# Graph attention layer on one core: another order of VectorE's and ScalarE's work in the first steps of block 0, and later sums

**Profile.** The page is one execution under the profiler, slowest core; times in us unless marked ns, Lnnn a source line. Parts: engine busy times, 40 slices in busy tenths (PEclk is TensorE's granted clock), DMA queues, the critical chain, the costliest instruction groups (busy, mean ns, idle before and its releaser), DMA issues.

```text
span 1496.2 us, 25761 instructions
## 1 busy us (share of the span) xinstructions
PE 1477.8 (99%) x6603; PEld 1224.6 (82%) x6603; DVE 1413.3 (94%) x1950; ACT 1363.4 (91%) x1899; POOL 1308.0 (87%) x568
## 2 busy tenths in 40 slices
PE   6999999999999999999999999999999999999998
PEld 5878888888888888888888888888888888888887
DVE  7879999999999999999999999999999999999996
ACT  7979989899889998899988998899988999889985
POOL 2569988899988999899998999889998999989995
PEclk9999999999999999999999999999999999999999
DMA  9367666565855577555765558556775557655682
GB/s 321 121 255 259 236 246 249 199 207 199 210 198 196 198 208 211 188 201 205 200 204 203 202 198 214 191 196 198 209 210 194 202 204 198 209 187 197 200 219 87
DMA packets 119581, 307.83 MB, mean 206 GB/s; under 512 B 34144, under 2 KB 52832, under 8 KB 119408
## 3 DMA queue, kind: packets, MB, share of 16 engines
q1 hardware_dynamic: 90112, 299.65, 57.7%
q0 software_dynamic: 29152, 7.37, 5.8%
q10 hardware_dynamic: 272, 0.26, 0.1%
HBM read 290.46 MB, written 25.20 MB: 211 GB/s over the span
## 4 chain that ended last, share of the span: by engine, by line
PE 98%; DVE 1%; DMA 1%; issue 0%; ACT 0%; DVEq 0%
PE psum L1107 31%; PE psum L1113 31%; PE psum L1109 31%; PE psum L1041 3%; PE psum L1031 1%; DMA x_sb<-x 1%; DVE stats L658 0%; PE psum L1063 0%; PE psum L1175 0%; DVE ring L793 0%; DVE ring L932 0%; DVE r_buf L798 0%; DVE ring L713 0%; PE psum L1149 0%; PE psum L1167 0%
## 5 line engine op out<-in xcount | busy, mean ns | idle before, releaser
L419 POOL TENSOR_TENSOR p_lo<-ring,p_hi 128x1024 fp32r<-128x1024 f32 x512 | 1246.2, 2488 | 124.4 <-ACT p_hi L562 116.6
L1107 PE MATMUL psum<-p_hi,node_hi 128*128 128x512 f32 x2048 | 798.6, 390 | 0.3 <-DVE ring L753 0.3
L1109 PE MATMUL psum<-p_hi,node_lo 128*128 128x512 f32 x2048 | 797.4, 389 | 0.0
L540 ACT ACTIVATE psum<-r_buf,neg_f,f 128x512 f32<-128x512 f32 x1022 | 753.3, 766 | 38.6 <-DVE ring L807 38.0
L807 DVE SCALAR_TENSOR_TENSOR ring<-psum,f,ring 128x512 f32<-128x512 f32 x1022 | 719.4, 746 | 48.6 <-ACT psum L540 36.0
L824 DVE TENSOR_TENSOR psum<-psum,ring 128x1024 f32<-128x1024 f32 x504 | 616.0, 1222 | 0.1
L562 ACT ACTIVATE p_hi<-ring 128x1024 fp32r<-128x1024 f32 x511 | 538.9, 1055 | 63.1 <-PE psum L1113 60.9
L1113 PE MATMUL psum<-p_lo,node_hi 128*128 128x512 f32 x2048 | 552.8, 389 | 1.6 <-POOL p_lo L419 1.6
L1113 PEld LDWEIGHTS psum<-p_lo,node_hi 128*128 128x128 f32 x2048 | 384.7, 188 | 82.0 <-POOL p_lo L419 2.1
L1107 PEld LDWEIGHTS psum<-p_hi,node_hi 128*128 128x128 f32 x2048 | 384.9, 188 | 80.9 <-issue 0.8
L1109 PEld LDWEIGHTS psum<-p_hi,node_lo 128*128 128x128 f32 x2048 | 384.9, 188 | 79.4
(11 more groups left out here) (93 smaller groups left out, 209.2 us busy)
## 6 DMA issues: line engine op xcount, KB each, us to landing
ring<-adj_t SPq DMA_DIRECT2D x256, 1024.0 KB, 4.7
x_sb<-x SPq DMA_DIRECT2D x16, 512.0 KB, 5.7
out<-ring SPq DMA_DIRECT2D x16, 512.0 KB, 3.0
out<-acc POOLq DMA_DIRECT2D x28, 256.0 KB, 4.5
r_buf<-r_rows SPq DMA_DIRECT2D x7, 512.0 KB, 5.5
ring<-x_plus_hw SPq DMA_DIRECT2D x1, 1024.0 KB, 5.2
out<-ring SPq DMA_DIRECT2D x3, 256.0 KB, 2.2
r_buf<-a SPq DMA_DIRECT2D x1, 256.0 KB, 3.8
```

Of the source, the lines that this page charges most:

```text
L419: nc.gpsimd.tensor_tensor(p_lo[:, k % LS, :], ring_f[:, k, :], p_hi[:, k % HS, :].bitcast(F32), ALU.subtract).then_inc(p_lo_ready, 1)
L540: nc.scalar.activation(psum[:, W0 + half, :], r_buf[:, row, half * 512:(half + 1) * 512], ACT.Relu, bias=neg_f1[:, bass.ts(jt, 1)], scale= ...
L1107: nc.tensor.matmul(psum[:, bank, :], node_hi[:, jt, features(bank)], p_hi[:, jt % HS, columns(bank)], start=(jt == 0), stop=False)
L1109: nc.tensor.matmul(psum[:, bank, :], node_lo[:, jt, features(bank)], p_hi[:, jt % HS, columns(bank)], start=False, stop=False)
```

**Starting point.**

| | before |
|---|---|
| median of 3 runs | 1497.96 us (1497.64 to 1498.18) |
| the profiled execution's own time | 1497.93 us |
| its span | 1496.2 us |
| TensorE busy | 1477.8 us (99%) |
| VectorE, ScalarE, GpSimd busy | 1413.3, 1363.4, 1308.0 us |
| TensorE in the chain that ended last | 98% of the span |
| start of steps 2, 3 and 4 on TensorE | 98.73, 101.45, 104.17 us |
| start of VectorE's masks of steps 2, 3, 4 | 94.53, 96.98, 99.42 us |

**Task.**

```python
# x (8192, 256) f32, adj (8192, 8192) int32 of 0 and 1, W (256, 256), a (512, 1)
h0 = jnp.maximum(_layernorm(x, axis=-1), 0.0)
h = h0 @ W
s1 = h @ a[:256, 0]
s2 = h @ a[256:, 0]
e = jax.nn.leaky_relu(s1[:, None] + s2[None, :], negative_slope=0.01)
e = jnp.where(adj > 0, e, jnp.float32(-9000000000000000.0))
out = x + h + jax.nn.softmax(e, axis=1) @ h0
```

**Change tried.** In block 0, steps 0 and 1 get their high parts (ScalarE), low parts (GpSimd) and products (TensorE) by halves of 512 rows, and TensorE does the high products of all four banks before the low ones. The weights of steps 1 to 3 are read from the PSUM banks of r, too, and the copy of r to SBUF comes after the mask of step 3. VectorE takes the last group's x + h right behind the mask of step 0. The running sum starts behind the mask of step 4 and stays four steps behind; at steps 12, 24 and 36 one more addition is made, so that it ends one step behind. The four small reductions to `fold` move from steps 4 to 7 into the first stage. The eight copies of x + h come with every second refill of the second half of block 0, not with one in four of the whole block.

```diff
--- before.py
+++ after.py
...
@@ -312,13 +313,15 @@
                     else:
                         sp.wait_ge(w_ready, b * (T * IH))
                     load_row(b + 1, slot)
-                with sp.Fori(1, Q) as q:
+                with sp.Fori(1, Q // 2 if first else Q) as q:
                     for u in range(U // 2):
                         refill_at(b, q, u)
-                        if first and u == 1:
-                            keep_xh(q)
                 if first:
-                    keep_xh(0)
+                    with sp.Fori(0, Q // 2) as q:
+                        for u in range(U // 2):
+                            refill_at(b, q + Q // 2, u)
+                            if u % 2 == 1:
+                                keep_xh(q * 2 + u // 2)
 
             def refill_at(b, q, u):
                 n = b * T + q * U + 2 * u
@@ -411,6 +414,15 @@
                 if last:
                     done.then_inc(lo_ready, 1)
 
+            def first_lows(step):
+
+                for half in range(IH):
+                    columns = slice(half * 512, (half + 1) * 512)
+                    pool.wait_ge(half_hi_ready if half == 0 else p_hi_ready, step + 1)
+                    nc.gpsimd.tensor_tensor(p_lo[:, step, columns], ring_f[:, step, columns],
+                                            p_hi[:, step, columns].bitcast(F32), ALU.subtract)\
+                        .then_inc(half_lo_ready if half == 0 else p_lo_ready, 1)
+
             def low(step, k, free=True):
 
                 pool.wait_ge(p_hi_ready, step + 1)
@@ -430,7 +442,10 @@
                 for k in range(U):
                     if first and k == LS - 1:
                         pool.wait_ge(last_h_ready, PG)
-                    low(b * T + k, k, not first or k >= LS)
+                    if first and k < 2:
+                        first_lows(k)
+                    else:
+                        low(b * T + k, k, not first or k >= LS)
                 if first:
                     for half in range(2):
                         for k in range(U):
@@ -541,21 +556,24 @@
                                          bias=neg_f1[:, bass.ts(jt, 1)], scale=f2[:, bass.ts(jt, 1)])\
                         .then_inc(w_ready, 1)
 
-            def first_weights():
-
-                for half in range(IH):
+            def first_weights(step, half):
+
+                if step == 0:
                     act.wait_ge(r_ready, 2 + half)
-                    nc.scalar.activation(psum[:, W0 + half, :], psum[:, S0 + half, :], ACT.Relu, bias=neg_f1[:, 0:1],
-                                         scale=f2[:, 0:1]).then_inc(w_ready, 1)
-
-            def high(step, k, free=True, first=False):
-
-                if first:
-                    act.wait_ge(t_ready[0], 1)
-                    nc.scalar.activation(p_hi[:, 0, 0:512], ring_f[:, 0, 0:512], ACT.Relu).then_inc(half_hi_ready, 1)
-                    act.wait_ge(t_ready[1], 1)
-                    nc.scalar.activation(p_hi[:, 0, 512:IB], ring_f[:, 0, 512:IB], ACT.Relu).then_inc(p_hi_ready, 1)
-                    return
+                else:
+                    act.wait_ge(t_ready[half], step)
+                nc.scalar.activation(psum[:, W0 + half, :], psum[:, S0 + half, :], ACT.Relu,
+                                     bias=neg_f1[:, step:step + 1], scale=f2[:, step:step + 1]).then_inc(w_ready, 1)
+
+            def first_highs(step, half):
+
+                columns = slice(half * 512, (half + 1) * 512)
+                act.wait_ge(t_ready[half], step + 1)
+                nc.scalar.activation(p_hi[:, step, columns], ring_f[:, step, columns], ACT.Relu)\
+                    .then_inc(half_hi_ready if half == 0 else p_hi_ready, 1)
+
+            def high(step, k, free=True):
+
                 act.wait_ge(t_ready[1], step + 1)
                 if free:
                     act.wait_ge(step_done, step - (HS - 1))
@@ -574,16 +592,27 @@
 
             def block_of_rows(b, row, first=False, last=False):
                 if first:
-                    first_weights()
-                for k in range(U):
+                    for half in range(IH):
+                        first_weights(0, half)
+                    for half in range(IH):
+                        first_highs(0, half)
+                    for half in range(IH):
+                        first_weights(1, half)
+                    first_weights(2, 0)
+                    for half in range(IH):
+                        first_highs(1, half)
+                    first_weights(2, 1)
+                    for half in range(IH):
+                        first_weights(3, half)
+                    high(2, 2, False)
+                    high(3, 3, False)
+
+                    act.wait_ge(r_copied, IH)
+                    weights(4, 4, row)
+                for k in range(4 if first else 0, U):
                     n = b * T + k
-                    if first and k == 0:
-                        high(0, 0, first=True)
-
-                        act.wait_ge(r_copied, IH)
                     weights(n + 1, k + 1, row)
-                    if not (first and k == 0):
-                        high(n, k, not first or k >= HS)
+                    high(n, k, not first or k >= HS)
                 if not first:
                     act.wait_ge(denom_ready, 2 * b)
                     with act.Fori(1, 1 + NC // U) as q:
@@ -755,6 +784,14 @@
                                         x_sb[:, T - G + PG * pair:T - G + PG * (pair + 1), :],
                                         ALU.add).then_inc(h_used, 1)
 
+            def folds(first):
+
+                dve.wait_ge(ident_ready, 2)
+                for q in range(first, first + 2):
+                    nc.vector.tensor_reduce(fold[:, q * SQ:(q + 1) * SQ],
+                                            ident[:, :].rearrange("p (q b) -> p b q", b=SQ), AX_X, ALU.add)\
+                        .then_inc(fold_ready, 1)
+
             for s in range(XS):
                 group(s, s, loaded=32)
             with dve.Fori(1, NI - 1) as i:
@@ -762,6 +799,8 @@
                     group(i * XS + s, s, 16 * i, 16 * (i + 2))
             for s in range(XS - 1):
                 group((NI - 1) * XS + s, s, 16 * (NI - 1), ahead=XS - 1 - s)
+                if s > 0:
+                    folds(2 * (s - 1))
             dve.wait_ge(last_s_ready, 1)
             nc.vector.tensor_copy(s_cols[:, T - G:T, :], last_s).then_inc(s_ready, 1)
             dve.wait_ge(s_ready, (NG - 1) * PG + 1)
@@ -793,6 +832,9 @@
                     nc.vector.scalar_tensor_tensor(out=ring_f[:, 0, columns], in0=psum[:, W0 + half, :],
                                                    scalar=f1[:, 0:1], in1=ring[:, 0, columns], op0=ALU.add,
                                                    op1=ALU.min).then_inc(t_ready[half], 1)
+            def copy_r():
+
+                dve.wait_ge(w_ready, 4 * IH)
                 for half in range(IH):
                     columns = slice(half * 512, (half + 1) * 512)
                     nc.vector.tensor_copy(r_buf[:, 0, columns], psum[:, S0 + half, :]).then_inc(r_copied, 1)
@@ -881,27 +923,42 @@
                         first_masked()
                     else:
                         masked(n, k, k, 16 * (b * Q + 1))
-                    if first and k == 1:
-                        take_last_h(0)
-                        take_last_h(1)
-                    if k > 0:
+                    if first:
+                        if k == 0:
+                            take_last_h(0)
+                            take_last_h(1)
+                        elif k == 3:
+                            copy_r()
+                        elif k == 4:
+                            start_sum(b, 0)
+                        elif k > 4:
+                            add_to_sum(n - 4, k - 4)
+                    elif k > 0:
                         if k == 1:
                             start_sum(b, 0)
                         else:
                             add_to_sum(n - 1, k - 1)
-                    elif not first:
+                    else:
                         add_to_sum(n - 1, U - 1)
                         turn_sums(b - 1)
                     if k == 1 and not first:
                         partial_sums(b - 1)
                     if k == U - 1 and not first:
                         denominators(b - 1)
-                    if first and k >= U - NQ:
-                        q = k - (U - NQ)
-                        dve.wait_ge(ident_ready, 2)
-                        nc.vector.tensor_reduce(fold[:, q * SQ:(q + 1) * SQ],
-                                                ident[:, :].rearrange("p (q b) -> p b q", b=SQ), AX_X, ALU.add)\
-                            .then_inc(fold_ready, 1)
+                if first:
+
+                    behind = 4
+                    for n in range(U, Q // 2 * U + U):
+                        masked(n, n, n % U, 16 * (n // U + 1))
```

(38 more changed lines are left out.)

**Estimate beforehand.** TensorE was taken to bound the kernel where the change acts, with ScalarE then setting the pace; step 3 near 99.8 instead of 101.45 us gives a gain of 1.6 us, hence 1496.3 us, between 1494.5 and 1498.6.

**Effect.** The kernel needs nearly the same time, 0.13% less.

The changed kernel takes 1496.36 us (median of 22 runs, 1495.37 to 1496.85), the kernel before in the same runs 1498.24 us (1497.41 to 1499.37). The ratio is 0.9987, with a 95% interval of 0.9982 to 0.9993: 1.9 us less, a small gain that lies clear of its uncertainty. The profiled execution took 1495.37 us, with a span of 1493.7 us.

What follows compares the result with a forecast made beforehand.

Steps and rivals of the forecast that it cites:

- Where the loss lay: Block 0, steps 0 and 1: waits for p_lo (1.64 us) and x + h plus half clock lose 4.26 us, all winnable.
- The half clock as a risk: TensorE in block 0: the clock is taken to hold; another 3 us fall would take nearly all the gain.
- The chain through ScalarE: Ahead of step 2: ScalarE sets the pace, high part done about 96.4 us, step 3 near 99.8 instead of 101.45.
- TensorE stays fed behind step 3: From step 3: p_lo has 0.3 to 0.8 us to spare; VectorE needs 2.45 us a step against 2.72.
- The late refills: Block 0: sums four steps behind may release adjacency slots too late; refill lead shrinks from about 11 to 4.7 us.
- The prediction's rival: Steps 8 to 15: each pair 1.5 us late from late refills, time about 1501.5 us; no separate chance given.
- Folds and copies: Folds fall into VectorE's idle time ahead of the masks; denser x + h copies in the second half cost nothing.

**Why the prediction was right, and which step missed.**

The forecast was 1496.3 us, from a gain of 1.6 us; the kernel took 1496.36 us, and from the first product on it became 1.99 us shorter. The forecast came from adding up ScalarE's work ahead of step 2 in the changed kernel, and that part held; what it called the loss in the kernel before was not the loss.

**The main cause.** The order of work on VectorE and ScalarE ahead of step 2 is what pays. TensorE cannot pass step 2 before its low part is there, and that follows mask 2 through ScalarE and GpSimd. Before, two things delayed mask 2. ScalarE's weights of step 1 waited for VectorE's copy of r (1.28 us), and mask 1 for them (0.85 us); and x + h (1.28 us) and the first sum (1.22 us) stood on VectorE between masks 1 and 2. With the weights read from PSUM and these duties moved, mask 1 starts 0.70 us sooner and mask 2 follows it 1.06 us closer. So GpSimd starts the low part of step 2 at 6.98 instead of 8.84 us behind TensorE's first product, 1.86 us sooner; step 3 starts 1.94 us sooner, and the end comes 1.99 us sooner. With GpSimd's low parts of steps 0 and 1 whole again and TensorE's order of before, the changed kernel kept the whole gain (1402.05 us from first product to last instruction, as with the change; 1495.90 us). With 2.44 us of small reductions put between masks 1 and 2 of the changed kernel, mask 2 ended 1.06 us later, step 3 started 1.06 us later, and 1.16 of the 1.99 us were lost. In that kernel VectorE has as much to do ahead of mask 2 as before the change, and mask 1 still starts 0.7 us sooner. That this part comes from the weights that no longer wait for the copy of r is read from the traces; no run put that wait back alone.

**Where the loss lay: wrong.** This is the step that failed. The prediction put the 4.26 us that the first two steps lost down to a wait of 1.64 us for the low part of step 0, a shorter one for x + h and a stretch at half clock, and called it the loss that the change removes. With that wait filled by repeated products, in the kernel before, the clock stayed at 1.00 instead of 0.50 from 94 to 96 us and the time stayed at 1498.09 against 1498.06 us. Wait and half clock ran inside the time that step 2's low part needed anyway: it was ready at about 100.3 us and its products began at 100.54. What the prediction left out is that VectorE's duties already set the pace before the change. An idle TensorE, and a slow one, on a path that another engine's chain overtakes a step later, cost nothing.

**The half clock as a risk: not borne out.** The prediction said that a fall of the clock would take nearly all of the gain. In the profile of the changed kernel it does not fall there. A wait of the same 1.64 us was followed by half clock (1.2 of 2.4 GHz) in the kernel before and by full clock in the changed one with its halves undone, and a wait of 2.50 us was not followed by half clock either. In 50 further executions of the kernel before, the mean granted clock was 1.000 in 14 and 0.997 to 0.999 in the others, and the half clock of the profile alone lowers the mean by 0.1%: the fall does not come in every execution. By the Trainium skill, page "TensorE: Matmul & The Clock Gate", section "Part 1: The HAM clock gate (the "warmup" mystery)", the gate looks at windows that run freely, so the same kernel can meet it differently from run to run. The mean clocks of these executions agree with that; the profiles do not separate it from the products that stood around the wait.

**The chain through ScalarE: right, but sized 0.3 us too long.** The prediction took ScalarE to set the pace and let the high part of step 2 end 7.4 us behind the first product and step 3 start 10.8 us behind it; they came at 6.90 (94.43 + 1.05 - 88.58) and 10.48. ScalarE in the changed kernel, from the weights of step 1 to the high parts of steps 2 and 3:

```profile
88.92 1.41 ACT L565 ACTIVATE psum<-psum,neg_f,f 128x512 f32<-128x512 f32 x2
...
91.15 1.14 ACT L572 ACTIVATE p_hi<-ring 128x512 fp32r<-128x512 f32 x2
...
93.75 0.75 ACT L565 ACTIVATE psum<-psum,neg_f,f 128x512 f32<-128x512 f32 x1 [0.15 <-DVE ring L849]
94.43 2.00 ACT L580 ACTIVATE p_hi<-ring 128x1024 fp32r<-128x1024 f32 x2
```

The halves overlap: two of the weights took 1.41 us instead of the 1.52 added up, two of the high part 1.14 instead of 1.26. Two more terms were wrong and nearly cancelled, which is luck. The prediction counted five half-row weights ahead of the high part of step 2; there are six, two for each of the steps 1, 2 and 3. And with five of them its terms come to 6.1 us, so that 0.8 of the 6.9 us between the end of step 0's high part and the end of step 2's stood for short waits for VectorE, which were two of 0.15 us. The high part came 0.47 us sooner than added up, step 3 0.3 us: that is the difference between 1.6 and 1.94 us.

**TensorE stays fed behind step 3: right, and narrowly.** No later wait of TensorE shows in the changed kernel. The prediction estimated 0.3 to 0.8 us to spare on the low part; it was 0.5 us at step 4, 0.6 at step 13, and 0.2 at step 16, where GpSimd first makes the low part of the last group's h0 (1.3 us), which the prediction did not count. The supply holds only because the sums lag. Caught up at once behind mask 4, they opened a hole of 2.50 us at step 5, and the kernel took 1500.16 us, 1.9 us more than before the change.

**The late refills: the mechanism was there, the price was not.** With the sums four steps behind, VectorE does wait for adjacency tiles, 0.7 us in two places of block 0, the longest 0.44 us ahead of mask 12; before, there was no such wait in block 0. The prediction's rival had 1.5 us for each of four pairs. TensorE's reserve took the 0.44 us.

**Folds and copies: right that they cost nothing where they now are, but not that they are indifferent.** Put back behind masks 4 to 7, the four reductions to `fold` lengthened the stretch from the first product to the last instruction by 0.95 us, in one profile; the copies of x + h put back to one in four refills over the whole block, by 0.83 us. The medians, 1497.41 and 1497.01 us, go the same way, but ten runs each do not set them clear of the changed kernel. Both act where TensorE's reserve is small, and not where the work stands: at step 13, behind the short lead of the refills and the extra addition of step 12, and again at step 16, behind GpSimd's low part of h0. The folds had been expected to cost under 0.2 us. So the moves of folds and copies bring no gain beyond what the order of the first steps brings, but they keep it from being lost.

**What to carry to other kernels.**

Before pricing a wait of the busiest engine, ask when its next inputs come: a wait is worth only what is left of it once the following step's inputs are as early as they can be. In a pipeline's first steps, look for small duties of a shared engine that stand between the masks (or whatever feeds the chain), and postpone them for as long as buffers allow; then the release of those buffers is the new limit. Reserve that a reordering uses up must be counted at the place where it is smallest, since work added anywhere ahead of it is paid there.

**What the runs showed of the hardware.**

- TensorE's granted clock fell to 0.50 behind a wait of 1.64 us in one profile, and stayed at 1.00 behind a wait of 1.64 us and one of 2.50 us in two others. Of 50 executions of the first of these kernels, 14 show a mean granted clock of 1.000, with which no such fall fits.
- GpSimd took 2.54 us for two low parts of 512 columns (in the profile with the reductions put between masks 1 and 2) and 2.35 to 2.40 us for one of 1024 in these steps: halving costs 0.15 to 0.2 us there.
- A copy of 1 MB from DRAM to DRAM, issued ahead of a 1 MB refill on the same queue, made VectorE's wait for that refill grow from 0.44 to 1.32 us.
